# Attention scores in column tiles, blocked layouts in HBM, and a last phase that finishes bank by bank

## What was changed

Five things are changed.

1. The scores of a block of 64 tokens are computed by 32 matmuls of 32 x 32 outputs (two tokens each, four column tiles) in place of 8 matmuls of 128 x 128 of which only the diagonal squares were used. ScalarE then takes one 128x256 copy in place of four 32x256 copies.
2. q, k and x lie in HBM in the order of the blocks in which they are loaded. A q or k block is read as 4 KB per partition (before: 4 pieces of 1 KB) and stored in pieces of 1 KB (before: 8 KB). Four stores are issued later in the list, and stores behind the q and k loads of the same step.
3. The fill of the block-diagonal matrix moves from GpSimd to ScalarE, and attended block 8 moves from the first to the second phase of the o product (the others behind it by a place).
4. The last phase runs bank by bank. Four pairs of weights are split ahead, in two slots more.
5. The part sums of rows 12 to 15 are taken in phases 10 and 11 (before: 11 and 12), ScalarE scales rows 8 to 11 in place of VectorE, and rows 12 to 14 are finished one by one on VectorE, row 15 on VectorE and ScalarE.

```diff
-WIDTH = {"score": 2, "av": 2, "lt": 2, "lra": 1, "gt": 1}
+WIDTH = {"score": 1, "av": 2, "lt": 2, "lra": 1, "gt": 1}
...
-         (MO, 0, 11), (MO, 1, 4), (MO, 1, 7), (MO, 1, 9), (MO, 1, 11),
-         (MO, 2, 4), (MO, 2, 7), (MO, 2, 9)]):
+         (MO, 1, 4), (MO, 1, 7), (MO, 1, 9), (MO, 1, 11),
+         (MO, 2, 4), (MO, 2, 7), (MO, 2, 9), (MO, 2, 11)]):
...
+AHEAD = {NPAIR - 5: (NPAIR - 4, NPAIR - 3), NPAIR - 4: (NPAIR - 2, NPAIR - 1), NPAIR - 3: (),
+         NPAIR - 2: (), NPAIR - 1: ()}
+SUMS_AHEAD = {NPAIR - 5: (NPAIR - 3, NPAIR - 2), NPAIR - 4: (NPAIR - 1,), NPAIR - 3: (),
+              NPAIR - 2: (), NPAIR - 1: ()}
+MORE_SLOTS = (NPAIR - 6, NPAIR - 5, NPAIR - 2, NPAIR - 1)
+LATE_STORE = {(MV, 0): 2, (MV, 3): 3, (MV, 4): 3, (MV, 13): 2}
...
-    d_x = din("xq", [4, 128, 4096])
+    d_x = din("xq", [4, 4, 128, 1024])
...
-    d_qk = [nc.dram_tensor(n, [4, 128, NTOK * 4], F32, kind="Internal").ap()
+    d_qk = [nc.dram_tensor(n, [16, 128, 4, 256], F32, kind="Internal").ap()
...
             def load_k(b):
...
                 sync.dma_start(out=KT.rearrange("p (g t) -> p g t", g=4),
-                               in_=d_qk[MK][:, :, b * 256:(b + 1) * 256]
-                               .rearrange("g p t -> p g t")).then_inc(S["k_ld"], 16)
+                               in_=d_qk[MK][b]).then_inc(S["k_ld"], 16)
...
             def scores(b, bk):
...
                 for u in range(8):
-                    inst = pe.matmul(PS[:, bk * 512 + u * 128:bk * 512 + (u + 1) * 128],
-                                     QS[:, u * 128:(u + 1) * 128], kv[:, 8 * u:8 * u + 8],
-                                     start=(u % 4 == 0), stop=(u % 4 == 3))
+                    for d in range(4):
+
+                        o, t = bk * 512 + u * 32, 8 * u + 2 * d
+                        inst = pe.matmul(PS[32 * d:32 * d + 32, o:o + 32],
+                                         QS[:, 16 * t:16 * t + 32], kv[:, t:t + 2],
+                                         start=(u == 0), stop=(u == 7))
...
-            for j, t in ((0, NPAIR - 2), (1, NPAIR - 2), (0, NPAIR - 1), (1, NPAIR - 1),
-                         (2, NPAIR - 2), (2, NPAIR - 1), (3, NPAIR - 2), (3, NPAIR - 1)):
-                pe.wait_ge(S["w_lo"], t + 1)
-                inst = unit(MF, t, j, False, t == NPAIR - 1)
-                if t == NPAIR - 1:
-                    inst.then_inc(S["last_mm"], 1)
+            f = 5 * NPH - 1
+            for j in range(4):
+                for t in range(4 * f, NPAIR):
+                    pe.wait_ge(S["w_lo"], t + 1)
+                    inst = unit(MF, t, j, t == 4 * f, t == NPAIR - 1)
+                    if t == 4 * f:
+                        low_rank_out(f, (j,))
+                inst.then_inc(S["last_mm"], 1)
...
             def take_attended(b, bk):
                 act.wait_ge(S["av_mm"], b + 1)
+                if b < 15:
+                    fill(b + 1)
...
-                if m == MF and (ph, s) in ((11, 2), (11, 3), (12, 0), (12, 1)):
-                    part_sums(10 + s if ph == 11 else 14 + s)
+                if m == MF and (ph, s) in ((10, 2), (10, 3), (11, 2), (11, 3)):
+                    part_sums(10 + s + 2 * (ph - 10))
...
             for n in range(12, 16):
                 parts_together(n)
-            last_sums(12)
-            last_sums(13)
-            last_factors(12)
-            last_factors(13)
-            last_sums(14)
-            last_sums(15)
-            last_normalise(14)
-            last_normalise(15)
+                last_sums(n)
+                last_normalise(n)
```

More of the change, by code:

```diff
@@ L82 @@
     SUMS_AT[(m * NPH + ph) * 4 + s] = n
-NROUND = 8
+AHEAD = {NPAIR - 5: (NPAIR - 4, NPAIR - 3), NPAIR - 4: (NPAIR - 2, NPAIR - 1), NPAIR - 3: (),
[4 more added lines that the diff above has]
+LATE_STORE = {(MV, 0): 2, (MV, 3): 3, (MV, 4): 3, (MV, 13): 2}
 def build_nc():
@@ L206, in build_nc @@
         WR = sbuf("WR", 4 * 1024)
-        TW = sbuf("TW", 4 * 1024)
+        with nc.sbuf_tensor("TW", [128, 4 * 1024], F32) as TW:
+            pass
+        WX = sbuf("WX", 2 * 2048)
         MISC = sbuf("MISC", 3328)
@@ L256, in build_nc @@
                   "lb_diff", "bias_ld", "last_mm", "part_sum", "part_sq",
-                  "next_sum", "next_sq", "last_sum", "last_dev", "last_nb", "act_nrm", "half_w", "half_x", "half_whi",
+                  "next_sum", "next_sq", "last_sum", "last_dev", "last_nb", "act_nrm", "row_nb", "half_w", "half_x", "half_whi",
                   "half_xhi", "half_wlo", "half_xlo"]
@@ L271, in wslot @@
             b = (w % 2) * 2048 + low * 1024
-            return WH[:, b:b + 1024]
+            return (WX if w in MORE_SLOTS else WH)[:, b:b + 1024]
         def ring(w):
@@ L333, in store_quadrants @@
                     if m < MV:
-                        dst = d_qk[m][l * 2 + q][:, i * 2048:(i + 1) * 2048]
-                        src = acc(z, q)
+                        dst = d_qk[m][i * 8:(i + 1) * 8, :, l * 2 + q, :].rearrange(
+                            "b p c -> p b c")
+                        src = acc(z, q).rearrange("p (b c) -> p b c", b=8)
                     else:
@@ L343, in load_x @@
             def load_x(i, j, p, sem):
-                sync.dma_start(out=xq(MQ, i, j, p), in_=d_x[i * 2 + j][:, p * 1024:(p + 1) * 1024]
+                sync.dma_start(out=xq(MQ, i, j, p), in_=d_x[i * 2 + j, p]
                                ).then_inc(S[sem], 16)
@@ L360, in load_q @@
                 sync.dma_start(out=QT.rearrange("p (g t) -> p g t", g=4),
-                               in_=d_qk[MQ][:, :, b * 256:(b + 1) * 256]
-                               .rearrange("g p t -> p g t")).then_inc(S["q_ld"], 16)
+                               in_=d_qk[MQ][b]).then_inc(S["q_ld"], 16)
             def load_k(b):
@@ L396, in store_rows @@
             def store_rows(n):
-                sync.wait_ge(S["ln_nrm"], n + 1)
+                sync.wait_ge(S["act_nrm"], n - 7)
                 sync.dma_start(out=d_out[first_token(n):first_token(n) + 128, :].rearrange(
@@ L405, in _ @@
                                ).then_inc(S[sw], 16)
-                sync.dma_start(out=xq(MQ, 0, 0)[:, c], in_=d_x[0][:, c]).then_inc(S[sx], 16)
+                sync.dma_start(out=xq(MQ, 0, 0)[:, c], in_=d_x[0, 0][:, c]).then_inc(S[sx], 16)
             for w in range(1, 4):
@@ L424, in _ @@
                     load_x(1, 1, t - 2, "x22")
-                if s == (2 if (m, ph) in ((MV, 0), (MV, 13)) else 1) and f:
-                    m0, ph0 = (f - 1) // NPH, (f - 1) % NPH
-                    store_quadrants(m0, ph0)
                 if m in (MQ, MK):
@@ L452, in _ @@
                         load_q(b)
+                if s == LATE_STORE.get((m, ph), 1) and f:
+                    m0, ph0 = (f - 1) // NPH, (f - 1) % NPH
+                    store_quadrants(m0, ph0)
                 if (m, ph, s) in ((MV, 11, 1), (MO, 0, 1)):
@@ L479, in _ @@
             store_rows(11)
-            for n in (12, 14, 13, 15):
+            for n in range(12, 16):
                 for a in (0, 2):
-                    if n < 14:
-                        sync.wait_ge(S["act_nrm"], 2 * (n - 12) + a // 2 + 1)
+                    if (n, a) == (15, 2):
+                        sync.wait_ge(S["act_nrm"], 5)
                     else:
-                        sync.wait_ge(S["ln_nrm"], 12 + 2 * (n - 14) + a // 2 + 1)
+                        sync.wait_ge(S["ln_nrm"], 8 + 2 * (n - 12) + a // 2 + 1)
                     sync.dma_start(out=d_out[first_token(n):first_token(n) + 128,
@@ L572, in mid_transposed, with low_rank_out @@
                 inst.then_inc(S["gt_mm"], 1)
-            def low_rank_out(f):
+            def low_rank_out(f, banks=range(4)):
                 pi, q = prod(f), cols(f)
@@ L587, in low_rank_out @@
                     lb = LB_L1
-                for tb in range(4):
+                for tb in banks:
                     inst = pe.matmul(bank(4 * (f % 2) + tb), mid[:, tb * 128:(tb + 1) * 128],
@@ L627, in _ @@
                             pe.wait_ge(S[OUT[kind]], n)
-                if f == 5 * NPH - 1 and s >= 2:
+                if f == 5 * NPH - 1:
                     continue
@@ L646, in _ @@
                         beside(m, ph, s * 4 + j)
-                if lora and s == (1 if f == 5 * NPH - 1 else 3):
+                if lora and s == 3:
                     inst = low_rank_out(f)
@@ L666, in weight_high @@
                     act.wait_ge(S[f"raw{w % 4}"], 16 * (w // 4 + 1))
+                before = {NPAIR - 6: (MF * NPH + 12) * 4, NPAIR - 5: (MF * NPH + 12) * 4,
+                          NPAIR - 4: w - 3, NPAIR - 3: w - 3, NPAIR - 2: w - 3,
+                          NPAIR - 1: w - 3}.get(w, w - 1)
                 if w >= 2:
-                    act.wait_ge(S["mm"], w - 1)
+                    act.wait_ge(S["mm"], before)
+                if w == NPAIR - 6:
+                    act.wait_ge(S["w_lo"], (MF * NPH + 12) * 4)
```

(100 more changed lines are left out.)

## The program it belongs to

```python
def attn(x, Wq, Wk, Wv, Wo):            # per token: 16 heads attend to 16 heads
    q, k, v = ((x @ W.T).reshape(B, S, 16, 128) for W in (Wq, Wk, Wv))
    scores = einsum('bshd,bsgd->bshg', q, k) / sqrt(128)
    out = einsum('bshg,bsgd->bshd', softmax(scores), v).reshape(B, S, 2048)
    return out @ Wo.T
def ffn(x, base_w, base_b, router_w, router_b, lora_A, lora_B):
    result = x @ base_w.T + base_b
    gate = top-2 of softmax(x @ router_w.T + router_b), renormalised      # 8 experts
    mid = einsum('nd,edr->ner', x, lora_A) * gate[:, :, None]              # rank 16
    return result + 2.0 * einsum('ner,erd->nd', mid, lora_B)
x = layernorm(x + attn(x, ...))
x = layernorm(x + ffn(x, ...))          # x: 8192 tokens of 2048 floats
```

## Baseline

| what | value |
|---|---|
| device time, median of 3 executions | 1714.52 us (1713.24 to 1714.55) |
| profiled execution, its own time | 1715.9 us |
| its span on the slowest core | 1714.4 us (cores: 1700.8 to 1714.4) |
| mean granted TensorE clock of that core | 0.991 |
| TensorE matmul busy | 1667.4 us (97%) |
| VectorE busy | 1145.8 us (67%) |
| ScalarE busy | 632.4 us (37%) |
| GpSimd busy | 36.5 us (2%) |
| TensorE waits in all: for ScalarE, VectorE, k blocks, v blocks, GpSimd | 9.8, 9.2, 7.3, 3.6, 1.2 us |

### One profiled run, no edit

How to read it: one execution, slowest core, us unless ns; L and a number is a source line. 1 busy time by engine, 2 the same in 40 slices (tenths; PEclk the granted TensorE clock), 3 DMA queues, 4 the chain that set the end, 5 groups by cost and what they waited for, 6 DMA issues and landing times.

```text
span 1714.4 us, 21787 instructions; the slowest of 8 cores (1700.8 to 1714.4 us)
## 1 busy us (share of the span) xinstructions
PE 1667.4 (97%) x7688; PEld 1380.1 (81%) x7688; DVE 1145.8 (67%) x1192; ACT 632.4 (37%) x705; POOL 36.5 (2%) x69
## 2 busy tenths in 40 slices
PE   7999999999999999999999999999999999999986
PEld 6888888888888888778888878888888888878764
DVE  3587666557766756676687353888866447689676
ACT  3333323333332335345433333333335442333244
POOL 0000000000000000000002212000000000000000
PEclk9999999999999999999999999999999999999998
DMA  9574288837427977656336554442635424234424
GB/s 266 178 186 145 74 224 242 223 109 208 147 75 196 260 224 217 205 187 208 126 124 232 185 173 131 153 145 96 225 125 184 135 81 141 86 111 138 169 74 172
DMA packets 104650, 282.07 MB, mean 165 GB/s; under 512 B 8288, under 2 KB 41184, under 8 KB 101216
## 3 DMA queue, kind: packets, MB, share of 16 engines
q1 hardware_dynamic: 104544, 280.68, 52.5%
HBM read 247.09 MB, written 33.55 MB: 164 GB/s over the span
## 4 chain that ended last, share of the span: by engine, by line
PE 87%; DVE 4%; DMA 4%; DVEq 2%; ACT 1%; issue 1%; POOL 0%; ACTq 0%; SPq 0%; POOLq 0%
PE PS L514 79%; DMA MISC<-k_rows 2%; PE PS L532 2%; PE PS L561 2%; PE PS L589 2%; PE PS L523 2%; DVE AC L960 1%; PE PS L545 1%; DMA v_rows<-AC 1%; DVE SR L1027 1%; ACT SR L694 1%; DMA MISC<-v_rows 1%; DVE TW L937 1%; DMA XR<-xq 0%; DVEq L1049 0%
## 5 line engine op out<-in xcount | busy, mean ns | idle before, releaser
L514 PE MATMUL PS<-WH,SR 128*128 128x512 f32 x4032 | 941.2, 393 | 9.2 <-DVE WH L942 8.2
L514 PEld LDWEIGHTS PS<-WH,SR 128*128 128x128 f32 x4032 | 754.9, 189 | 171.0 <-issue 16.8
L514 PE MATMUL PS<-SR,WH 128*128 128x512 f32 x2688 | 611.7, 390 | 9.8 <-ACT SR L841 9.8
L514 PEld LDWEIGHTS PS<-SR,WH 128*128 128x128 f32 x2688 | 506.1, 188 | 115.0 <-issue 9.7
L669 ACT CAST WH<-TW 128x1024 fp32r<-128x1024 f32 x160 | 168.0, 1050 | 583.9 <-PE PS L514 554.2
L942 DVE TENSOR_TENSOR WH<-TW,WH 128x1024 fp32r<-128x1024 f32 x160 | 196.3, 1227 | 232.2 <-ACT WH L669 232.0
L942 DVE TENSOR_TENSOR WH<-WR,WH 128x1024 fp32r<-128x1024 f32 x119 | 145.7, 1225 | 277.0 <-ACT WH L669 277.0
L669 ACT CAST WH<-WR 128x1024 fp32r<-128x1024 f32 x119 | 124.8, 1048 | 373.9 <-PE PS L514 352.6
L1027 DVE TENSOR_TENSOR SR<-XR,SR 128x1024 fp32r<-128x1024 f32 x199 | 243.1, 1222 | 10.8 <-ACT SR L694 10.6
L694 ACT CAST SR<-XR 128x1024 fp32r<-128x1024 f32 x199 | 208.4, 1047 | 6.2 <-DMA XR<-xq 6.1
L937 DVE TENSOR_TENSOR TW<-WR,TW 128x1024 f32<-128x1024 f32 x160 | 195.8, 1223 | 5.8 <-DMA WR<-wk 2.0
(11 more groups left out here) (106 smaller groups left out, 406.2 us busy)
## 6 DMA issues: line engine op xcount, KB each, us to landing
WR<-wk SPq DMA_DIRECT2D x56, 512.0 KB, 7.4
WR<-wv SPq DMA_DIRECT2D x56, 512.0 KB, 6.1
WR<-wo SPq DMA_DIRECT2D x56, 512.0 KB, 4.4
WR<-bw SPq DMA_DIRECT2D x56, 512.0 KB, 4.0
WR<-wq SPq DMA_DIRECT2D x55, 512.0 KB, 8.2
XR<-xq SPq DMA_DIRECT2D x39, 512.0 KB, 11.9
TW<-wq SPq DMA_DIRECT2D x16, 512.0 KB, 6.5
q_rows<-AC SPq DMA_DIRECT2D x8, 1024.0 KB, 6.6
```

The costliest lines, as they stand in the source:

```text
L514: inst = pe.matmul(out, stat, mov, start=(first and c == 0 and n == 0), stop=(last and c == 1 and n == 2))
```

## On the chip

New time over old: 0.9757, so faster.

The changed kernel takes 1672.71 us (median of 4 executions, 1671.91 to 1673.1), against 1714.49 us before: 41.8 us less, a ratio of 0.9757 with a 95% interval of 0.974 to 0.9774.

What follows compares the result with a forecast made beforehand. TensorE, busy for 97% of the span, was taken to bound the kernel, so only its waits, work and tail count. The terms 8 + 4 + 1 + 7 + 3 - 5 gave 18 us, so 1696.5 us, range 1684 to 1709.

Steps and rivals of the forecast that it cites:

- the cost of the scores: Score blocks: 64 quarter-width matmul records in place of 16 lose 0.3 us a block, 5 us over 16 blocks.
- four tiles side by side: Score blocks: column tiles working at once would save up to 1.3 us a block; not the value put in the sum.
- The waits for k blocks: TensorE's waits of 3.43 and 3.03 us: larger pieces and stores behind the loads give about 8 us with small follow-ups.
- The v block and GpSimd's fill: TensorE's waits: using the v block later gives 4 us, removing the wait for GpSimd's fill 1 us.
- The wait in FFN phase 12: Last two phases, 5.17 us wait for split weights and slow matmuls behind: part sums a phase earlier give 7 us.
- The tail: VectorE's last sums: rows 12 to 14 can finish under the matmuls, but VectorE stays late; only 3 us gained.
- the rival: Scores: small matmuls cost half of 0.12 us each, 31 us more in all, 1722.5 us; chance of slower 0.11.

## Afterwards

### Why the prediction was wrong

The kernel was forecast at 1696.5 us, 18 us faster, and came out at 1672.71 us, 41.8 us faster. The direction held, and five of the six terms of the sum came out near their size; the step that failed is the cost of the scores, which was put at a loss of 5 us and was a gain of about 14.

**The scores, the main cause of the measured outcome.** The forecast took a block of 64 narrow matmul records to cost 0.3 us more than 16 wide ones, 5 us lost over 16 blocks, and named four tiles side by side only as a possibility worth up to 1.3 us a block. In the traces a block takes 0.69 us in place of 1.70, from its first record to the next product's. Putting the wide scores back into the changed kernel cost 13.7 us (1686.44 us), and the tiles alone in the old kernel saved about 13 us (1702.6 and 1702.8 us against 1713.1 to 1718.2). That term was off by some 19 us, and it explains most of the missing 24. The reason is shown too: with the same narrow matmuls ordered so that eight in a row use one column tile, a block takes 1.84 us and the kernel 1690.5 us, 17.8 us more. The records of one tile start 32 ns apart in either order; only when the tile changes with every matmul do four of them start 7 ns apart and run side by side. By the Trainium skill, page "TensorE: Matmul & The Clock Gate", section "Measured speedup vs the span model", three column tiles of 32 columns with 512 moving columns have a measured speedup of 2.38; here, with four tiles and only 32 moving columns, the factor is 1.84 / 0.69 = 2.7, so the measurement agrees in kind. By that row the side-by-side case deserved the larger chance. What has to be kept from the other side is small: matmuls around a block take 0.11 us longer, with either order of the tiles. The page "TensorEngine Tiling (Array Packing)" of the Trainium skill, section "Key Properties", says that a change of the tiling mode drains the engine; this trace fits that, but no run here isolates it.

**The waits for k blocks: size about right, one of two causes not shown.** 8 us were forecast, from larger pieces in HBM and from stores behind the loads. On the slowest core the waits fell from 7.3 to 0.2 us, and the slow matmuls behind one of them went as well (a block of 3.75 us in place of 1.95, and the next 60 records in 14.80 us in place of 13.89): about 10 us. The stores are shown to count: with them put back ahead of the loads the changed kernel took 1677.8 and 1682.5 us. The layout is not: with the old layout of q and k the changed kernel took 1672.51 us, no more than with the new one. Whether the larger pieces help while the stores stand ahead stays open. Two kernels with the stores ahead differ: the old kernel with tiled scores and the old layout waited 1.7 to 9.2 us for k blocks on its cores, the changed kernel with its stores put back 1.1 to 4.8 us, but they differ in more than the layout.

**The v block and GpSimd's fill.** 4 and 1 us were forecast, from using the v block later and from moving the fill of a matrix to ScalarE. The stretch from the first attended values to FFN phase 12 became 6.7 us shorter; the waits in it were 2.98 us for the v block and 1.2 us for GpSimd, and slow matmuls behind the first cost 1.2 us in its block and 0.7 us in the next 54. Neither part was run by itself, so their shares rest on the traces.

**The wait in FFN phase 12.** 7 us were forecast from taking part of the row sums of the last layernorm a phase earlier on VectorE, which was late with split weights. The phase became 8.2 us shorter, and this move alone, in the old kernel, saved 7 us (4 to 10). The clock had been at half behind the 5.17 us wait (0.54 over 5.25 us) and is full (1.00) now.

**The tail.** 3 us were forecast because VectorE would stay late. The last phase and tail became 2.9 us shorter: the last three rows follow each other on VectorE at 4.46 us each, and row 15 starts 5.1 us behind the last matmul. No run isolates this part.

**The range and the rival.** The way to slower took each narrow matmul record as half of a wide one's 0.12 us; in the unfavourable order it costs 1.84 / 64 = 0.029 us, in the kernel's order 0.011. The range of 1684 to 1709 us missed the measured time, since its low end left no room for the overlap. With a gain of 14 us for the scores in place of the loss of 5, the same sum gives 1677.5 us; the 4.8 us left lie in the waits, whose terms were each 1 to 2 us too small.

### What to carry to other kernels

Where only diagonal blocks of a matmul are wanted, try narrow matmuls in separate column tiles, with neighbours in the instruction list in different tiles. In this kernel they paid only in that order; the order of two loops was worth 17.8 us. Price a form that the old trace doesn't contain by both of its bounds (side by side, and one after another), and let the range hold both. Look in the load queue at what stands ahead of a late load: a store that waits for another engine did the harm here (5 to 10 us), and with the stores moved away the size of the pieces made no difference.

### What the runs showed of the hardware that was not expected

- Four column tiles of 32 columns overlap even with 32 moving columns: 64 records in 0.69 us (10.8 ns each), against 1.84 us (28.8 ns each) one tile after another. Records in different tiles start 7 ns apart, those in one tile 32 ns apart.
- A k block that comes late can cost more than its wait. In the old kernel with tiled scores a wait of 3.48 us was followed by 60 matmul records in 16.29 us in place of 13.9, with a granted clock of 0.50 over the first 5.2 us. Not every such wait is: in the old kernel the clock was 0.50 behind a wait of 3.43 us and 0.63 behind one of 2.98, but 1.00 behind one of 3.03.
- The cores of the kernel before differed by 13.6 us in one execution (1700.8 to 1714.4), and the waits for k blocks with them (0.3 us on a core of 1702.2 us, 7.3 us on that of 1714.4); with these waits gone all eight lie within 2.2 us. As the slowest core counts, the metric gained more from that part than the cores that hardly waited did.
